# Attention scores on four row quarters with the PSUM banks dealt anew, and the shared expert's down product moved behind the routed tiles

### Which function is being tuned?

```python
x = layernorm(x + recurrent_block(x))                  # a scan over 112 steps
q, k, v = proj(x, Wq), proj(ctx, Wk), proj(ctx, Wv)    # 16 heads of 16, padded to 32 columns here
score = einsum('bhqd,bhkd->bhqk', q, k) / sqrt(16)     # 112 x 375 per head, masked
x = layernorm(x + (softmax(score) @ v) @ Wo.T + bo)
shared = (silu(x @ Wg.T) * (x @ Wu.T)) @ Wd.T          # Wd.T is the down product
routed = swiglu_of_expert[argmax(x @ gate)](x * sigmoid(max(x @ gate)))
x = layernorm(x + shared + routed)
```

### What was edited?

Each score product takes only the 32 partitions of its own head, of `q_bd` and of the keys, so that the four heads of a group lie on four different row quarters of TensorE, and all four are issued together, into banks 0 to 3, once the exponentials of the group before have read these. Turned probabilities go to banks 4 and 5, the values' product to bank 6, and the projections of keys and values share bank 7 with the turned values. The order of VectorE and ScalarE in a group is arranged anew. The shared expert's down product and its additions, 8 sequences, stand after the routed tiles on TensorE and VectorE; the result is written from `att`, since `h1`'s place still holds the shared expert's hidden values.

```diff
-            def score(b, par, g, h):
-                hh = 4 * g + h
-                if h == 0:
-                    pe.wait_ge(qbd_ready, LEAD + b * 4 + (g + 1))
-                    pe.wait_ge(kp_moved, LEAD + b * 4 + (g + 1))
-                pe.wait_ge(exp_ready, LEAD + b * H + max(hh - 2, 0))
-                mm(bank[hh % 3][0:L, 0:S2], q_bd[g % 2][:, h, :], k_t[par][:, g, :],
-                   start=True, stop=True).then_inc(sc_ready, 1)
+            def scores(b, par, g):
+                pe.wait_ge(qbd_ready, LEAD + b * 4 + (g + 1))
+                pe.wait_ge(kp_moved, LEAD + b * 4 + (g + 1))
+                pe.wait_ge(exp_ready, LEAD + b * H + 4 * g)
+                for h in range(4):
+                    mm(bank[h][0:L, 0:S2], q_bd[g % 2][32 * h:32 * h + 32, h, :], k_t[par][32 * h:32 * h + 32, g, :],
+                       start=True, stop=True).then_inc(sc_ready, 1)
...
+                    if g < 3:
+                        scores(b, par, g + 1)
+                    elif not last:
+                        scores(nxt, 1 - par, 0)
+                    turn_probs(b, g, 0)
+                    turn_probs(b, g, 1)
+                    if g == 0 and not first:
+                        values(b - 1, 1 - par, 3)
+                    if not last:
...
+                        k_project(nxt, 1 - par, g, bank[7])
+                    turn_probs(b, g, 2)
+                    turn_probs(b, g, 3)
+                    if g > 0:
+                        values(b, par, g - 1)
+                        if not last:
+                            pe.wait_ge(kp_moved, LEAD + nxt * 4 + (g + 1))
                             v_project(nxt, 1 - par, g - 1, bank[7])
...
-            pe.wait_ge(acc_ready, B)
             turn_in(0, 0, 1)
             pe.wait_ge(routed_in, 16 * E)
             pe.wait_ge(route_ready, 2)
+            pe.wait_ge(hid_ready, 8)
...
             down(1, NT - 1, NT // 2 - 1)
+            pe.wait_ge(rhid_ready, LEAD + NT)
+            for b in range(B):
+                if b >= 4:
+                    pe.wait_ge(acc_ready, b - 3)
+                for c in range(C):
+                    last = mm(bank[b % 4][0:L, 0:DM], hid[:, c, b * L:(b + 1) * L], wd[:, c, :],
+                              start=(c == 0), stop=(c == C - 1))
+                last.then_inc(down_ready, 1)
...
                 for g in range(4):
+                    if g == 0 and not last:
+                        prepare_mask(nxt, 1 - par, loads)
+                    if g == 1 and not first:
+                        divide(b - 1)
                     for h in range(4):
                         if g < 3:
                             maximum(b, g + 1, h)
                         elif not last:
                             maximum(nxt, 0, h)
+                        if h == 0:
+                            move_probs(b, g, 0)
+                    if not last:
+                        move_k(nxt, 1 - par, g, bank[7])
+                    move_probs(b, g, 2)
+                    if g > 0 and not last:
+                        move_v(nxt, 1 - par, g - 1, bank[7])
...
-            for b in range(B):
-                dve.wait_ge(down_ready, b + 1)
-                v.tensor_tensor(acc[0:L, b, :], bank[4 + b % 2][0:L, 0:DM], x2[0:L, b, :], ALU.add).then_inc(acc_ready, 1)
...
+            for b in range(B):
+                dve.wait_ge(down_ready, b + 1)
+                v.tensor_tensor(acc[0:L, b, :], bank[b % 4][0:L, 0:DM], x2[0:L, b, :], ALU.add).then_inc(acc_ready, 1)
             for b in range(B + 1):
                 if b < B:
                     dve.wait_ge(back_in[b], 16)
+                    dve.wait_ge(acc_ready, b + 1)
                     v.tensor_tensor(acc[0:L, b, :], acc[0:L, b, :], att[0:L, b, :], ALU.add).then_inc(sum_ready, 1)
```

More of the change, by code:

```diff
@@ L407, in _ @@
                 sp.wait_ge(y_ready, b + 1)
-                sp.dma_start(out[b], h1[0:L, b, :]).then_inc(y_out, 16)
+                sp.dma_start(out[b], att[0:L, b, :]).then_inc(y_out, 16)
             sp.wait_ge(y_out, 16 * B)
@@ L628, in turn_probs @@
                 for k in range(KC):
-                    last = nc.tensor.transpose(bank[3 + h % 2][0:KW, k * L:(k + 1) * L],
+                    last = nc.tensor.transpose(bank[4 + h % 2][0:KW, k * L:(k + 1) * L],
                                                prob[h][0:L, k * KW:(k + 1) * KW], ident[0:L, 0:L])
@@ L641, in values @@
                     for h in range(4):
-                        last = mm(bank[5][32 * h:32 * h + 32, g * L:(g + 1) * L], v_t[par][0:KW, k, 4 * g + h, :],
+                        last = mm(bank[6][32 * h:32 * h + 32, g * L:(g + 1) * L], v_t[par][0:KW, k, 4 * g + h, :],
                                   prob_t[g % 2][0:KW, k, h * L:(h + 1) * L], start=(k == 0), stop=(k == KC - 1),
@@ L657, in batch @@
                 for g in range(4):
[L658 to L669, removed]
-                            pe.wait_ge(vp_moved, LEAD + b * KC + KC)
[L671 to L676, removed]
+                    if g < 3:
+                        scores(b, par, g + 1)
+                    elif not last:
+                        scores(nxt, 1 - par, 0)
@@ L677, in batch @@
+                    turn_probs(b, g, 0)
[3 more added lines that the diff above has]
+                    if not last:
+                        if g == 0:
+                            pe.wait_ge(ctx_in[1 - par], loads * 32)
+                            pe.wait_ge(vp_moved, LEAD + b * KC + KC)
+                        elif g == 1:
                             pe.wait_ge(att_ready, LEAD + b)
+                        else:
@@ L678, in batch @@
                             pe.wait_ge(vp_moved, LEAD + nxt * KC + (g - 1))
-                            v_project(nxt, 1 - par, g - 1, bank[7])
+                        k_project(nxt, 1 - par, g, bank[7])
[5 more added lines that the diff above has]
+                            pe.wait_ge(kp_moved, LEAD + nxt * 4 + (g + 1))
+                            v_project(nxt, 1 - par, g - 1, bank[7])
+                    elif not first:
+                        if last:
+                            pe.wait_ge(vp_moved, LEAD + b * KC + KC)
+                        else:
+                            pe.wait_ge(kp_moved, LEAD + nxt * 4 + 1)
+                        turn_values(b - 1)
@@ L721, in _ @@
             pe.wait_ge(cleared, 2)
-            for h in range(4):
-                score(0, 0, 0, h)
+            scores(0, 0, 0)
             batch(0, 0, 1, first=True)
@@ L729, in _ @@
             values(B - 1, 1, 3)
+            pe.wait_ge(att_ready, LEAD + B - 1)
             turn_values(B - 1)
@@ L1089, in maximum @@
                 dve.wait_ge(sc_ready, LEAD + b * H + (hh + 1))
-                v.tensor_reduce(row_max[g % 2][0:L, h:h + 1], bank[hh % 3][0:L, 0:S2], AX.X,
+                v.tensor_reduce(row_max[g % 2][0:L, h:h + 1], bank[h][0:L, 0:S2], AX.X,
                                 ALU.max, negate=True).then_inc(max_ready, 1)
@@ L1097, in move_probs @@
                 v.tensor_copy(prob_t[g % 2][0:KW, :, h * L:(h + 1) * L],
-                              bank[3 + h % 2][0:KW, 0:KC * L].rearrange("p (k q) -> p k q", k=KC)).then_inc(pt_moved, 1)
+                              bank[4 + h % 2][0:KW, 0:KC * L].rearrange("p (k q) -> p k q", k=KC)).then_inc(pt_moved, 1)
             def divide(b):
@@ L1110, in batch @@
                 for g in range(4):
+                    if g == 0 and not last:
+                        prepare_mask(nxt, 1 - par, loads)
+                    if g == 1 and not first:
+                        divide(b - 1)
                     for h in range(4):
-                        if h == 3 and g > 0 and not last:
-                            move_v(nxt, 1 - par, g - 1, bank[7])
                         if g < 3:
@@ L1265, in _ @@
                     dve.wait_ge(inv_std_ready, b)
-                    v.tensor_scalar(h1[0:L, b - 1, :], acc[0:L, b - 1, :], mean_var[:, b - 1, 0:1],
+                    v.tensor_scalar(att[0:L, b - 1, :], acc[0:L, b - 1, :], mean_var[:, b - 1, 0:1],
                                     stat[0:L, 159 + b:160 + b], ALU.subtract, ALU.mult).then_inc(y_ready, 1)
@@ L1366, in copy_values @@
                 act.wait_ge(ot_ready, LEAD + b)
-                nc.scalar.copy(o_raw.rearrange("p g q -> p (g q)"), bank[5][:, 0:4 * L]).then_inc(o_copied, 1)
+                nc.scalar.copy(o_raw.rearrange("p g q -> p (g q)"), bank[6][:, 0:4 * L]).then_inc(o_copied, 1)
             def exponent(b, g, h, fresh=False):
@@ L1373, in exponent @@
                     act.wait_ge(pt_ready, LEAD + b * H + (hh - 3))
-                a(prob[h][0:L, :], bank[hh % 3][0:L, 0:S2], ACT.Exp, bias=row_max[g % 2][0:L, h:h + 1]).then_inc(exp_ready, 1)
+                a(prob[h][0:L, :], bank[h][0:L, 0:S2], ACT.Exp, bias=row_max[g % 2][0:L, h:h + 1]).then_inc(exp_ready, 1)
             def copy_probs(b, g, h):
@@ L1379, in copy_probs @@
```

(11 more changed lines are left out.)

### What does the profiler show before the change?

How to read it: one execution, slowest core, us unless ns; L and a number is a source line. 1 busy time by engine, 2 the same in 40 slices (tenths; PEclk the granted TensorE clock), 3 DMA queues, 4 the chain that set the end, 5 groups by cost and what they waited for, 6 DMA issues and landing times.

```text
span 1078.5 us, 27678 instructions
## 1 busy us (share of the span) xinstructions
PE 982.9 (91%) x8834; PEld 672.0 (62%) x8834; DVE 717.1 (66%) x2414; ACT 473.8 (44%) x1382; POOL 450.2 (42%) x1655
## 2 busy tenths in 40 slices
PE   5589999999999999999999998899999997999992
PEld 2236666666666666666666666566666665665551
DVE  6478888888888888888888854556565654422224
ACT  1173555555555555555555521444444442302221
POOL 0001777777777777777777730111111130201113
PEclk9799999999999999999999999999999998799996
DMA  5002400000000000000000005000000015000112
GB/s 145 0 1 92 119 0 0 0 0 0 0 0 0 0 0 0 0 0 0 0 0 0 0 2 235 21 23 23 22 21 21 0 59 234 26 23 30 39 39 83
DMA packets 15911, 34.00 MB, mean 32 GB/s; under 512 B 6944, under 2 KB 10912, under 8 KB 14688
## 3 DMA queue, kind: packets, MB, share of 16 engines
q1 hardware_dynamic: 13760, 28.04, 7.7%
q0 software_dynamic: 2112, 5.51, 1.7%
HBM read 29.87 MB, written 5.51 MB: 33 GB/s over the span
## 4 chain that ended last, share of the span: by engine, by line
PE 84%; DVE 6%; issue 4%; ACT 3%; DMA 2%; POOL 1%; POOLq 0%; SPq 0%; DVEq 0%; ACTq 0%
PE bank L516 9%; PE spread_banks L621 8%; PE spread_banks L556 5%; PE bank L578 4%; PE bank L605 4%; PE bank L593 4%; PE spread_banks L521 4%; PE bank L548 4%; PE bank L565 4%; PE bank L570 4%; PE spread_banks L792 3%; DVE gram_w L1004 3%; PE spread_banks L759 2%; PE bank L817 2%; PE bank L506 2%
## 5 line engine op out<-in xcount | busy, mean ns | idle before, releaser
L1090 DVE TENSOR_REDUCE arena<-spread_banks 112x1 f32<-112x375 f32 x128 | 70.0, 547 | 79.3 <-PE spread_banks L621 78.5
L1544 POOL TENSOR_TENSOR arena<-tables,small 128x448 f32<-128x448 f32 x32 | 29.8, 933 | 218.5 <-PE spread_banks L621 177.2
L621 PE MATMUL spread_banks<-tables,arena 128*112 128x375 f32 x256 | 104.6, 492 | 9.3 <-ACT arena L1374 7.1
L1374 ACT ACTIVATE arena<-spread_banks,arena 112x375 f32<-112x375 f32 x128 | 73.0, 578 | 61.0 <-DVE arena L1090 60.8
L1342 ACT ACTIVATE q_now<-q_one,cols 128x16 f32<-128x16 f32 x112 | 34.4, 307 | 131.1 <-DVE q_one L1027 131.1
L516 PE MATMUL bank<-m_b,p_bd 128*128 128x128 f32 (+1 forms) x338 | 89.6, 347 | 1.1 <-POOL p_bd L1525 1.1
L516 PE MATMUL bank<-outer,p_bd 128*128 128x128 f32 x336 | 88.4, 345 | 0.0
L1317 ACT COPY s_b<-bank 128x512 f32<-128x512 f32 x113 | 66.1, 585 | 23.0 <-PE bank L516 16.3
L1525 POOL TENSOR_TENSOR p_bd<-q_now,mask_b 128x128 f32<-128x128 f32 x112 | 45.5, 406 | 57.1 <-ACT q_now L1342 56.7
L1476 POOL COPY now<-tables 128x53 f32 (+1 forms) x113 | 25.9, 229 | 101.2 <-DVE tables L964 96.9
L578 PE MATMUL bank<-gram_w,k_bd 128*128 128x64 f32 x224 | 45.5, 285 | 16.0
(11 more groups left out here) (275 smaller groups left out, 2540.3 us busy)
## 6 DMA issues: line engine op xcount, KB each, us to landing
tables<-in_w_r SPq DMA_DIRECT2D x8, 1536.0 KB, 11.0
arena<-in_ctx_t SPq DMA_DIRECT2D x8, 375.0 KB, 3.2
rows_dram<-in_c_zero SPq DMA_DIRECT2D x1, 1792.0 KB, 8.3
arena<-rows_dram POOLq DMA_DIRECT2D x14, 128.0 KB, 2.3
out_dram<-w_out POOLq DMA_DIRECT2D x14, 128.0 KB, 2.0
arena<-in_w_shared SPq DMA_DIRECT2D x1, 1536.0 KB, 6.7
mask_i<-in_mask SPq DMA_DIRECT2D x8, 187.5 KB, 3.5
arena<-in_xt SPq DMA_DIRECT2D x1, 896.0 KB, 4.9
```

What stands on the lines that cost most here:

```text
L621: mm(bank[hh % 3][0:L, 0:S2], q_bd[g % 2][:, h, :], k_t[par][:, g, :], start=True, stop=True).then_inc(sc_ready, 1)
L1090: v.tensor_reduce(row_max[g % 2][0:L, h:h + 1], bank[hh % 3][0:L, 0:S2], AX.X, ALU.max, negate=True).then_inc(max_ready, 1)
L1374: a(prob[h][0:L, :], bank[hh % 3][0:L, 0:S2], ACT.Exp, bias=row_max[g % 2][0:L, h:h + 1]).then_inc(exp_ready, 1)
```

### How fast was the old version?

| what | value |
|---|---|
| time, median of 3 runs | 1080.17 us (1079.27 to 1080.49) |
| the profiled execution's own time | 1080.06 us |
| its span in the profile | 1078.5 us |
| mean granted TensorE clock, share of full speed | 0.971 |
| busy, share of the span | PE 91%, DVE 66%, ACT 44%, POOL 42% |
| row maximum of a head (DVE, L1090), x128 | 547 ns each, 70.0 us in all |
| exponential of a head (ACT, L1374), x128 | 578 ns each, 73.0 us in all |
| copy of turned probabilities, DVE L1097 / ACT L1379, x64 each | 498 / 440 ns each |
| move of projected keys (DVE, L1079), x32 | 602 ns each |

### What was predicted before the run?

The prediction took TensorE to bound the kernel in attention and the scan; 1080 less 45 us in attention and 7 net from moving the down product gave 1028 us, 8 times in 10 between 1012 and 1050.

### Faster or slower?

Change in run time: -4.8%.

| | before | after |
|---|---|---|
| time, median | 1079.72 us (1078.44 to 1080.49, 4 runs) | 1028.44 us (1025.13 to 1029.5, 4 runs) |
| the profiled execution's own time / span | 1080.06 / 1078.5 us | 1028.15 / 1026.5 us |
| mean granted TensorE clock | 0.971 | 0.969 |
| busy: PE, DVE, ACT | 982.9, 717.1, 473.8 us | 934.9, 713.7, 469.2 us |

The ratio is 0.9521 (95% interval 0.9497 to 0.9545): 51 us less. TensorE's busy time fell by 48 us; the other engines do the same work as before.

A forecast was written before the change was run, and what follows sets the result against it.

The forecast's parts named there:

- TensorE bounds attention: Attention: TensorE sets the pace at 28.25 us a sequence, scores hold it for 13 us of each, with little idle time.
- Row quarters run side by side, a group's four scores in about 0.8 us: Attention scores: four products on different row quarters overlap, about 0.8 us a group instead of 3.3.
- TensorE's work per sequence falls from 28 to 18 or 19 us: Attention: with overlapping scores, TensorE's work per sequence falls from about 28 us to 18 or 19.
- The 3.3 us for four scores: Attention before the change: the time the prediction took a group's four scores to hold TensorE.
- Waits then bring the sequence back to 22.3 us: Attention: VectorE's work and waits for the group's exponentials return part of the gain; 22.3 us a sequence, 6 us less.
- the total of 45 us: Attention: predicted saving of 6 us a sequence over 7.5 sequences, 45 us.
- The down product leaves the hand-over, 14 us less, and comes back as 7 at the end: Routed tiles: 13.98 us leave the hand-over; final additions start 8 us later, one back-to-back pass returns about 1; net gain 7.
- The rival, scores of 3 us a group at 1111 us, if quarters didn't overlap: Attention: scores stay some 3 us, exponential waits add 1.2 us to each of 32 groups; 1111 us; chance of slower 0.07.

### Why was the prediction right, and where a term was off?

The main cause of the measured outcome is that the four score products of a group (four heads), laid on four different row quarters and issued together, run side by side on TensorE: 0.83 us instead of 2.52. With whole products in the otherwise unchanged new kernel the time was 1069.6 us, against 1028.44 with quarters and about 1080 before. The forecast was 1028 us. That it fits so closely is partly luck, since two of its terms were too large and offset each other.

- **TensorE bounds attention.** Right, and it still does: a sequence went from 28.25 to 22.04 us, predicted 22.3, and a usual group of 5.36 us shows no gap on TensorE.
- **Row quarters run side by side, a group's four scores in about 0.8 us.** Right, 0.83 us. The Trainium skill, "TensorE: Matmul & The Clock Gate", section "Why this matters for your kernels", says that a product over 32 rows takes as long as one over 128 and that the gain is concurrency. The traces agree: four on one quarter took 2.70 us, four whole ones 2.52, four on different quarters 0.83.
- **TensorE's work per sequence falls from 28 to 18 or 19 us.** This is the mis-sized term. The 3.3 us for four scores came from adding busy rows that overlap at their ends; the place they held was about 2.5 us. Passing back to whole products costs another 0.2 us in the turns. So the work fell by about 6 us: TensorE was busy for 27.0 of 28 us before and for 21.3 of 22 us after.
- **Waits then bring the sequence back to 22.3 us.** The waits for the whole group's exponentials hardly appear: TensorE's idle time ahead of the scores is 7.0 us in the whole execution, where it was 9.3, as the exponentials are taken while TensorE does other work of the group. This error offset the one before it: less was saved and less was given back, so the total of 45 us (measured 46.1 with the attention half alone) fits better than its terms.
- **The new order by itself.** The prediction gave it no term. With whole products the new order and banks alone took 3.6 us off (ratio 0.9970), so of the 46.1 us some 42 are the quarters' (46.1 less 3.6; with the whole change, 1069.6 less 1028.44 is 41).
- **The down product leaves the hand-over, 14 us less, and comes back as 7 at the end.** Right in mechanism and nearly in size. The first routed tile comes 14.5 us sooner behind the shared expert's up products, but its first products now wait about 1 us longer behind the turn of its rows, 2.44 to 2.47 us against 1.51. TensorE's program waits for the shared expert's last hidden values before it loads the experts' numbers, and the products start 2.0 us after these values, as they did after the last addition before. The stretch from the last tile to the end grew from 20.3 to 27.4 us, since the final additions start only when all eight down products are added. With the down product moved and attention as before, the kernel took 6.1 us less, predicted 7.
- **The rival, scores of 3 us a group at 1111 us, if quarters didn't overlap.** Its condition did not hold. When it was forced by putting all four products on one quarter, the kernel took 1106.97 us, though by other means than the rival gave: passages between quarter and whole products (by estimate 12 us) and a granted clock of 0.90 from the first score to the last (by estimate 24 us), not longer waits for exponentials, as TensorE's idle time ahead of the scores was 5.3 us in all.

### What carries over to other kernels?

Small contractions gain on TensorE when products on different row quarters stand next to each other in the program; a quarter product alone between whole products is no shorter, and made this kernel slower (1180.92 us against 1079.98). Here the four took a PSUM bank each, so deal the banks for all four first. Count TensorE's work by the distance between starts, not by busy rows that overlap. Work moved behind a last stage should be weighed with what can only begin after it: here half of what the hand-over gained was paid again at the end (7.1 of 14.5 us).

### What did the runs show of the hardware that was not expected?

Passing between products over 32 rows and over all rows costs TensorE about 0.2 us each way at full clock: with each score on its quarter but in the old order, score to turn took 0.81 us and turn to score 0.51 (granted clock 1.00 from 810.3 to 812.2 us), instead of 0.63 and 0.32. The kernel before shows the same step at another place: its score right behind the values' product, whose weights are 32 columns wide, took 0.81 us. The Trainium skill, "TensorEngine Tiling (Array Packing)", section "Tiling Modes", states that changing the tiling mode drains TensorE; these numbers agree.

The granted clock fell where quarter products ran one at a time: 0.75 over 50 us in which TensorE was busy for 49, with quarter products in the old order, and 0.91 over 20 us with all four on one quarter. In the same 20 us with whole products it was 1.00. A key projection fell to 2.40 us from 1.28 in such a stretch, with a granted clock of 0.50. So a TensorE that the records show as busy can still be at half clock.

The change itself is not free of it. At the start of attention, where short scores on four quarters are followed by a wait of 2.78 us, the granted clock was 0.67 from 682 to 690 us, and 0.62 with the attention half alone; with whole products in the same order it was 1.00 there. By estimate that costs 0.33 x 8 = 2.6 us. From 690 to 840 us, with four quarters side by side and TensorE busy for 146 of 150 us, it was 1.00.
